# The last stage of a two-layer graph kernel: larger tiles, rows held in SBUF, and scales by ScalarE

## What was changed

The tile of the last stage grows from 896 to 1,024 nodes (`NT` from 7 to 8), so there are 49 tiles. Sixteen tiles of `x1` are held in SBUF instead of eight (the second eight in `hg`, which the gathers of the second layer use only in part), and fourteen of them are loaded ahead of the last sums. VectorE takes the statistics of nine tiles ahead of the loop of `finish`, into a table that keeps them for all nodes. The scale is made by ScalarE, as the exponential of -0.5 times the logarithm of the variance plus epsilon, three tiles ahead of its own normalisation; GpSimd has nothing more to do in this stage. ScalarE normalises seven of a tile's eight rows and VectorE the eighth; the relu moves behind the transpose, to the copy out of PSUM. The loops of SyncE, VectorE and ScalarE are written out.

```diff
--- before.py
+++ after.py
@@ -34,7 +34,7 @@
-NT = 7
+NT = 8
...
+HELD = 16
...
-        minus_half = sb("minus_half", [P, 2 * NT])
+        node_parts = sb("node_parts", [P, NT, 6])
+        node_table = sb("node_table", [P, NN, NT, 2])
+        node_logs = sb("node_logs", [P, NB * J])
+        node_rstd = sb("node_rstd", [P, NB * J])
+        node_nbias = sb("node_nbias", [P, NB * J])
...
@@ -335,6 +337,8 @@
         def piece(t, at, tiles):
             return t[:, at * P:(at + tiles) * P].rearrange("p (k d) -> p k d", d=D)
         n_x = [piece(t, NT * u, NT) for t in big for u in range(4)]
+        n_x += [hg[:, NT * u:NT * (u + 1), :] for u in list(range(SETS * J // NT, AHEAD * 2 * J // NT))
+                + list(range(SETS * J // NT))]
         three_d = lambda t: t[:].rearrange("p a b -> p (a b)")
         l_h = [piece(three_d(m_strip), 0, NT), piece(flat(m_dense), 0, NT)]
 
@@ -353,15 +357,17 @@
         r_picked = [own_sc, a_tok, q_tok, v_tok]
 
         TAIL = (N - (NN - 1) * P * NT) // NT
-        TAIL_ROWS = N - (NN - 1) * P * NT - TAIL * NT
         LOADS = 12
         KEY_LOADS = 6
         FIRST_GATHERS = 11
+        ON_ACT = 7
+        MOMENTS_AHEAD = 9
+        SCALES_AHEAD = 3
         LAST_LEAD = 6
         TYPE_LOADS = 6
         COPIES = 20
         PREP_STEPS = 35
-        CONSTS = 8
+        CONSTS = 7
         SUMS = 4
         ROUNDS = (NB - AHEAD) // AHEAD * AHEAD
 
...
-                if exists(n - 5, NN):
-                    sp.wait_ge(out_ready, ready)
-                    last_store(n - 5, (u + 3) % 4)
+            def load_rows(n):
+                if n >= HELD:
+                    sp.wait_ge(out_ready, n - HELD + 1)
+                sp.dma_start(n_x[n % HELD], node_rows(x1, n)).then_inc(rows_in[n % HELD], 16)
 
             sp.wait_ge(added, 16 * J * NB)
-            for n in range(8):
-                sp.dma_start(n_x[n], node_rows(x1, n)).then_inc(third.loaded[n], 16)
+            for n in range(HELD - 2):
+                load_rows(n)
             sp.wait_ge(added2, 16 * J * NB)
-            for n in range(8):
-                last_body(n, n)
-            with sp.Fori(8, NN - 15, 8) as n:
-                for u in range(8):
-                    last_body(n + u, u)
-            for n in range(NN - 8, NN + 5):
-                last_body(n, n % 8)
+            for n in range(NN + 2):
+                if n < NN:
+                    if n >= 4:
+                        sp.wait_ge(out_stored[n % 4], 16 * (n // 4))
+                    sp.dma_start(l_sum[n % 4], node_rows(agg, n)).then_inc(pair_in[n % 4], 16)
+                if n + HELD - 3 < NN and n > 0:
+                    load_rows(n + HELD - 3)
+                if n >= 2:
+                    sp.wait_ge(out_ready, n - 1)
+                    last_store(n - 2, (n - 2) % 4)
             for u in range(4):
-                sp.wait_ge(out_stored[u], 16 * (NN // 4) + (16 if u == (NN - 1) % 4 else 0))
+                sp.wait_ge(out_stored[u], 16 * len(range(u, NN, 4)))
 
 
         @block.gpsimd
...
@@ -469,25 +467,9 @@
             nc.gpsimd.iota(edge_no[:], [[1, EG]], base=0, channel_multiplier=0).then_inc(const_pool, 1)
             nc.gpsimd.iota(rel_no[:], [[1, R]], base=0, channel_multiplier=0).then_inc(const_pool, 1)
             nc.gpsimd.iota(part_no[:], [[0, 1]], base=0, channel_multiplier=1).then_inc(const_pool, 1)
-            nc.gpsimd.memset(minus_half[:], -0.5).then_inc(const_pool, 1)
             nc.gpsimd.iota(head_no[:], [[1, 4], [0, P]], base=0, channel_multiplier=0).then_inc(const_pool, 1)
             pool.wait_ge(const_pool, CONSTS)
 
-
-            def node_scale(s, n, u):
-                pool.wait_ge(s.var, n + 1)
-                if is_past(n, 2):
-                    pool.wait_ge(s.h, NT * (n - 1))
-                part = slice(NT * u, NT * (u + 1))
-                nc.gpsimd.tensor_tensor(rstd[:, part], var_e[:, part], minus_half[:, part], ALU.pow
-                                        ).then_inc(s.rstd, 1)
-
-            def node_scales(s):
-                node_scale(s, 0, 0)
-                node_scale(s, 1, 1)
-                with pool.Fori(2, NN - 1, 2) as n:
-                    for u in range(2):
-                        node_scale(s, n + u, u)
 
             pool.wait_ge(pads_ready, 1)
             nc.gpsimd.memset(flat(k_blk), 0.0).then_inc(blocks_zero, 1)
@@ -612,45 +593,6 @@
             nc.vector.tensor_tensor(own_edge[:], edge_of_row[:], edge_no[:], ALU.is_equal)
             nc.vector.tensor_tensor(head_cols[:], edge_of_row[0:BR, 0:1].unsqueeze(2).to_broadcast([BR, 4, P]),
                                     head_no[0:BR], ALU.is_equal).then_inc(const_ready, 1)
-
-
-            def node_moments(s, n, u):
-                v = u % 2
-                dve.wait_ge(s.loaded[u], n * 2 + 16 - 2 * u)
-                if is_past(n, 2):
-                    dve.wait_ge(s.bias, n - 1)
-                for k in range(NT):
-                    nc.vector.bn_stats(stats[:, NT * v + k, :], n_x[u][:, k, :]).then_inc(s.stats, 1)
-                here, = counts(dve, NT * (n + 1))
-                dve.wait_ge(const_pool, CONSTS)
-                dve.wait_ge(s.stats, here)
-                for k in range(NT):
-                    nc.vector.bn_aggr(mv[:, NT * v + k, :], stats[:, NT * v + k, :]).then_inc(s.mv, 1)
-                dve.wait_ge(s.mv, NT * (n + 1))
-                nc.vector.tensor_scalar(var_e[:, NT * v:NT * (v + 1)], mv[:, NT * v:NT * (v + 1), 1], EPS, None,
-                                        ALU.add).then_inc(s.var, 1)
-
-            def node_bias(s, n, v):
-                dve.wait_ge(s.rstd, n + 1)
-                if is_past(n, 2):
-                    dve.wait_ge(s.h, NT * (n - 1))
-                part = slice(NT * v, NT * (v + 1))
-                nc.vector.scalar_tensor_tensor(nbias[:, part], mv[:, part, 0], -1.0, rstd[:, part],
-                                               ALU.mult, ALU.mult).then_inc(s.bias, 1)
-
-            def node_body(s, n, u):
-                if exists(n, NN):
-                    node_moments(s, n, u)
-                if exists(n - 1, NN):
-                    node_bias(s, n - 1, (u + 1) % 2)
-
-            def node_pass(s):
-                for n in range(8):
-                    node_body(s, n, n)
...
@@ -1012,26 +954,48 @@
                 rel_body(b, b % SETS)
 
 
-            def finish(n, u):
-                r = l_sum[u % 4]
-                dve.wait_ge(pair_in[u % 4], n * 4 + 16 - 4 * (u % 4))
+            def moments(n):
+                dve.wait_ge(rows_in[n % HELD], 16 * (n // HELD + 1))
+                if n >= 1:
+                    dve.wait_ge(node_moments, NT * n)
+                for k in range(NT):
+                    nc.vector.bn_stats(node_parts[:, k, :], n_x[n % HELD][:, k, :]).then_inc(node_part, 1)
+                dve.wait_ge(node_part, NT * (n + 1))
+                for k in range(NT):
+                    nc.vector.bn_aggr(node_table[:, n, k, :], node_parts[:, k, :]).then_inc(node_moments, 1)
+
+            def biases(n):
+                dve.wait_ge(node_scale, n + 1)
+                nc.vector.scalar_tensor_tensor(node_nbias[:, NT * n:NT * (n + 1)], node_table[:, n, :, 0], -1.0,
+                                               node_rstd[:, NT * n:NT * (n + 1)], ALU.mult, ALU.mult
+                                               ).then_inc(node_bias, 1)
+
+            def normalise(n):
+                if n >= 2:
+                    dve.wait_ge(nT_psum, n - 1)
+                for k in range(ON_ACT, NT):
+                    last = nc.vector.tensor_scalar(l_h[n % 2][:, k, :], n_x[n % HELD][:, k, :],
+                                                   node_table[:, n, k, 0:1], node_rstd[:, NT * n + k:NT * n + k + 1],
+                                                   ALU.subtract, ALU.mult)
+                last.then_inc(h_part, 1)
+
+            def finish(n):
+                r = l_sum[n % 4]
+                dve.wait_ge(pair_in[n % 4], 16 * (n // 4 + 1))
                 dve.wait_ge(nself_psum, n + 1)
-                nc.vector.tensor_tensor(r, n_self_ps(u % 2), r, ALU.add).then_inc(self_added, 1)
+                nc.vector.tensor_tensor(r, n_self_ps(n % 2), r, ALU.add).then_inc(self_added, 1)
                 dve.wait_ge(self_added, n + 1)
-                nc.vector.scalar_tensor_tensor(r, r, 0.0, n_x[u], ALU.max, ALU.add).then_inc(out_ready, 1)
-
-            def last_body(n, u):
-                node_body(third, n, u)
-                if exists(n - 4, NN):
-                    finish(n - 4, (u + 4) % 8)
-
-            for n in range(8):
-                last_body(n, n)
-            with dve.Fori(8, NN - 7, 8) as n:
-                for u in range(8):
-                    last_body(n + u, u)
-            for n in range(NN, NN + 4):
-                last_body(n, n % 8)
+                nc.vector.scalar_tensor_tensor(r, r, 0.0, n_x[n % HELD], ALU.max, ALU.add).then_inc(out_ready, 1)
+
+            for n in range(-MOMENTS_AHEAD, NN):
```

(130 more changed lines are left out.)

## The program it belongs to

```python
def _layernorm(x, axis=-1, eps=1e-05):
    m = jnp.mean(x, axis=axis, keepdims=True)
    v = jnp.var(x, axis=axis, keepdims=True)
    return (x - m) / jnp.sqrt(v + eps)
...
    x = x + _L0_gnn_ref(h, edge_index_t, edge_type_3, ...)      # x1 in the kernel
    h = jnp.maximum(_layernorm(x, axis=-1), 0.0)
    # in _L1_gnn_ref, with x the h above:
        agg = jax.ops.segment_sum(msg, dst, num_segments=num_entities)
        out = agg + x @ self_loop_weight + bias
        return jax.nn.relu(out)
    x = x + _L1_gnn_ref(h, ...)
```

## Baseline

| | us |
|---|---|
| median of 3 runs | 3487.73 |
| the profiled execution's own time | 3490.35 |
| its span in the trace | 3488.2 |
| VectorE busy, whole span | 2901.1 (83%) |
| ScalarE busy, whole span | 2684.3 (77%) |
| TensorE busy, whole span | 2819.7 (81%) |
| first load of `agg` issued | 3221.3 |
| last pass of `finish` ends | 3482.4 |
| last stores of `out` issued | 3482.4 and 3482.8 |
| TensorE, busy from 3280 to 3320 | 27.3 of 40, at a granted clock of 0.87 |

### Profiler output for the unedited kernel

How to read it: one execution, slowest core, us unless ns; L and a number is a source line. 1 busy time by engine, 2 the same in 40 slices (tenths; PEclk the granted TensorE clock), 3 DMA queues, 4 the chain that set the end, 5 groups by cost and what they waited for, 6 DMA issues and landing times. The chain is left out here.

```text
span 3488.2 us, 112174 instructions
## 1 busy us (share of the span) xinstructions
PE 2819.7 (81%) x41360; PEld 2035.1 (58%) x41360; DVE 2901.1 (83%) x7825; ACT 2684.3 (77%) x6427; POOL 2577.1 (74%) x2030
## 2 busy tenths in 40 slices
PE   3799989899898988888886677778787877785776
PEld 2577777777777777767774334434443444343665
DVE  6688888888888888878884688888888888886998
ACT  4688888888888888878884677777777777775776
POOL 7777777787777777777773687888888888886332
PEclk9899999999999999999997899999999999998888
DMA  8644444444444444444443333333333333333787
GB/s 264 182 87 87 82 85 85 85 86 83 85 85 85 86 87 85 80 80 84 85 78 53 77 40 40 41 41 41 41 41 41 40 41 41 41 40 44 258 297 270
DMA packets 356661, 311.77 MB, mean 89 GB/s; under 512 B 61885, under 2 KB 315602, under 8 KB 355897
## 3 DMA queue, kind: packets, MB, share of 16 engines
q0 software_dynamic: 150528, 128.58, 26.2%
q1 hardware_dynamic: 203054, 180.37, 17.2%
q10 hardware_dynamic: 2954, 1.61, 0.2%
HBM read 156.06 MB, written 128.47 MB: 82 GB/s over the span
## 5 line engine op out<-in xcount | busy, mean ns | idle before, releaser
L504 POOL DMA_INDIRECT hg<-in_x,gather_idx x784 | 808.3, 1031 | 238.9 <-issue 237.4
L1496 PE MATMUL psum<-w_rel,hTs 128*128 128x512 f32 x784 | 400.0, 635 | 134.4 <-DVE own_sc L956 100.2
L1496 PE MATMUL psum<-w_rel,hTd 128*128 128x512 f32 x784 | 401.6, 636 | 119.9 <-DVE own_sc L956 90.6
L537 POOL DMA_INDIRECT hg<-x,g_idx x392 | 391.6, 999 | 130.1 <-issue 130.1
L1136 ACT COPY k_blk<-psum 32x1024 f32<-32x1024 f32 x392 | 393.6, 1004 | 73.2 <-PE psum L1330 62.0
L1123 ACT COPY a_blk<-a_turned 32x1024 f32<-32x1024 f32 x392 | 409.0, 1043 | 9.6
L1496 PEld LDWEIGHTS psum<-w_rel,hTs 128*128 128x128 f32 x784 | 137.3, 195 | 319.4 <-DVE own_sc L956 140.4
L1496 PEld LDWEIGHTS psum<-w_rel,hTd 128*128 128x128 f32 x784 | 137.2, 195 | 303.9 <-DVE own_sc L956 131.8
L1380 PE MATMUL psum<-a_blk,vT 128*32 128x128 f32 x6272 | 194.5, 276 | 126.9 <-issue 126.8
L1202 ACT ACTIVATE deviation<-mv,eps_col 128x4 f32<-128x4 f32 x98 | 29.2, 298 | 328.6 <-DVE mv L885 328.6
L1380 PEld LDWEIGHTS psum<-a_blk,vT 128*32 128x32 f32 x6272 | 170.7, 111 | 147.3 <-issue 147.3
(11 more groups left out here) (213 smaller groups left out, 8700.6 us busy)
## 6 DMA issues: line engine op xcount, KB each, us to landing
m_dense<-m_strip SPq DMA_DIRECT2D x1568, 32.0 KB
agg<-b_self SPq DMA_DIRECT2D x98, 256.0 KB
x<-in_x SPq DMA_DIRECT2D x20, 1250.0 KB
hg<-in_x,gather_idx POOLq DMA_INDIRECT x784
k_blk<-x SPq DMA_DIRECT2D x28, 448.0 KB, 3.8
a_blk<-x SPq DMA_DIRECT2D x28, 448.0 KB, 3.9
hg<-x,g_idx POOLq DMA_INDIRECT x392
own_sc<-agg SPq DMA_DIRECT2D x14, 448.0 KB, 4.5
```

Source lines behind the costliest of these rows:

```text
L504: nc.gpsimd.indirect_dma_start(hg[:, 2 * J * v + s, :], None, x, bass.IndirectOffsetOnAxis(ap=gather_idx[:, b, s:s + 1], axis=0)).then_inc ...
L537: nc.gpsimd.indirect_dma_start(hg[:, J * q + j, :], None, x1, bass.IndirectOffsetOnAxis(ap=g_idx[:, J * q + j:J * q + j + 1], axis=0)).the ...
L1496: last = nc.tensor.matmul(y[:, 512 * a:512 * (a + 1)], r_T[u][:, P * j:P * (j + 1)], w_rel[:, 4 * a:4 * (a + 1), :].rearrange("p r o -> p ...
```

## Forecast, written ahead of the run

VectorE was taken to bound the last stage, transfers close behind: 3226 + 201 + 29 + 2.5 = 3458.5 for the last finish against 3482.4, 24 us less, cut to 22 for the transfers; predicted 3466 us, range 3457 to 3479.

## On the chip

Faster: a run takes 1.0% less time than it did.

The changed kernel takes 3457.65 us (median of 6 runs, 3452.51 to 3461.23), against 3490.07 us for the kernel before (6 runs). The ratio is 0.9898, 95% interval 0.9882 to 0.9915: by this ratio 35.6 us faster, between 29.7 and 41.2. The two medians differ by 32.4 us, inside that interval. The forecast was 3466 us and a gain of 22 us.

The account below looks back on a forecast made before the run.

Parts of the forecast that it names:

- The statistics move into the idle time, and the first finish waits only for its rows of `agg`: Start of the last stage: nine tiles' statistics fill VectorE's idle 16 us; first finish at about 3226, a gain of 5.5 us.
- VectorE bounds the stage: Last stage: VectorE, busy 37.7 of 40 us in the kernel before, sets the pace, with the transfers close behind.
- A tile costs VectorE 5.15 us: Last stage, tile of 1,024 nodes: statistics, aggregation, two passes and an estimated 0.35 us for the rest take VectorE 5.15 us.
- 39 periods: Last stage: the tiles during which VectorE still takes statistics, 201 us in all; the last nine tiles carry none, 29 us.
- ScalarE stays under VectorE: Last stage: ScalarE's seven activations plus an estimated 1.6 us for copy, logarithm and exponential take 4.4 us a tile.
- The way to slower: Last stage: ScalarE's chain and VectorE's bias stall each other, 5.5 us a tile, kernel about 3502 us; slower given 0.03.
- The transfers set a floor near 3456, at 296 GB/s: Last stage: 69.7 MB left after the sums need 235 us from 3221 at 296 GB/s, so 3456.
- the floor's 2 us: Last stage: part of the 24 us gain expected lost to the transfers, so 22 us was taken.
- Nothing changes behind the last finish: End of the kernel: what follows the last finish, which ended at 3482.4 before, was claimed to stay the same.

## Looking back

### Why the prediction was right in direction and too small in size

**The main cause.** The last stage, from the first load of `agg` to the end, shrinks from 266.9 to 236.8 us, for two reasons of similar weight, less one loss. First, VectorE stood idle ahead of the last sums, and the statistics of seven more tiles now run there: with VectorE held back after two tiles, the stage took 252.9 us, 16.1 us more. Second, a node takes less time on VectorE: the period per row of a tile falls from 0.666 to 0.617 us, and with only two tiles ahead the stretch from the first load of `agg` to the last store is still 19.6 us shorter than before. The loss is the last store, whose end comes 11.0 us after its issue instead of 5.4 us: cut into 96 and 10 partitions it took 3.2 us, and the stage 229.5 us. The larger tile by itself brings little: with tiles of 896 nodes in the new program the stage took 239.3 us, 2.5 us more. These differences are read from the traces, stage against stage; the variants that ran on one chip differ among themselves in kernel time as in the stage, to about 3 us. What sixteen held tiles, the moved relu and the row that VectorE normalises are worth singly was not measured.

**The statistics move into the idle time, and the first finish waits only for its rows of `agg`: right.** Forecast 4.7 us behind the first load, measured 3.8 us. Nine tiles of statistics are through when the loads go out, and a tenth follows while the rows of `agg` arrive. It hangs on ScalarE making the scales. With GpSimd making them behind its issues of the sums (an addition and a power for each tile), VectorE waited 10.7 us at its first bias and the stage took 9.9 us more, at an unchanged period of 4.933 us.

**VectorE bounds the stage: right.** It is busy 39.45 of 40 us while tiles carry statistics, and its period stays at 4.93 us whether the first pass of `finish` comes 3.8, 13.2 or 20.2 us behind the first load.

**A tile costs VectorE 5.15 us: the step that failed.** It measured 4.933 us; over 39 periods that is 8.5 us. The terms were 1.66 us of statistics, 0.66 of aggregation, 2.49 for the two passes and an estimated 0.35 for the rest (they add up to 5.16). Between starts the rows show 1.67, 0.56, 2.40 and 0.31 us. The aggregation was priced at its busy time before, which holds the end of the last instruction; its successor then waited for that, and now does not. The two passes were priced at their durations, 1.09 us each, times 8/7; but in the new program with tiles of 896 nodes they and their successors start 1.12 and 1.01 us apart, and with 1,024 nodes 1.25 and 1.15, a factor of 1.13. So the period was added up from durations where the distances between starts decide. The period before (4.66 us) held waits that the rewritten program no longer has: with tiles of 896 nodes it needs 4.404 us.

**ScalarE stays under VectorE: right.** Forecast 4.4 us a tile, with 1.6 us estimated for the copy, the logarithm and the exponential; these last 1.02, 0.29 and 0.21 us. In the changed kernel its copies of the transposed tile start 4.03 us apart where it does not yet wait for TensorE (3220.03, 3224.06, 3228.09), and no pass of `finish` waits for its scales. The way to slower, 5.5 us a tile, did not come.

**The transfers set a floor near 3456, at 296 GB/s: wrong.** The 296 GB/s were what VectorE's pace asked for and not what the queues could carry: three moves of 458,752 bytes in a period of 4.66 us are 295 GB/s, three of 524,288 in 4.93 us are 319, which is what the changed kernel shows, and in the first 40 us of its last stage it moves 335 GB/s. Its last pass ended 225.8 us behind the first load of `agg`, where the floor stood at 235. The 2 us taken off for it were not due. Once the first rows are there, transfers show only near the end: in the last nine tiles, without statistics, VectorE waits 0.95 and 2.23 us for rows of `agg`. From the end of the 39 periods to the end of the last pass it took 29.6 us, for 31.5 forecast.

**Nothing changes behind the last finish: wrong, and in the other direction.** Forecast 5.8 us from the end of the last pass, measured 11.0. The last tile has 848 nodes, 106 partitions of eight rows where it was 102 of seven. While its store runs, the DMA share is 0.12, which is two of 16 engines. Cut into 96 and 10 partitions the tail was 7.8 us shorter. The Trainium skill ("DMA: Bandwidth & Descriptors", section "Why a DMA increments its semaphore by 16 and not by 1") says that a transfer runs on the largest number of engines up to 16 that divides the slowest dimension larger than one on both of its sides; 106 gives 2, 102 gives 6 and 96 gives 16. By that rule, the traces agree: the share is 0.12 with 106 partitions, at most 0.35 in any microsecond of the tail with 102, and 0.76 in the first whole one with 96 and 10.

The errors sum up: 0.9 us at the start, 8.5 in the periods, 1.9 behind them, less 5.2 at the end, are 6.1 us; the sum before the floor's 2 us gave 243.0 us for the stage and 236.8 were measured. With those 2 us, 8 of the 13.6 us between the forecast gain of 22 us and the measured 35.6 are accounted for. The rest, 5.5 us, lies ahead of the last stage and is no larger than the interval of the comparison, which reaches from 29.7 to 41.2. Its cause is open: moving the tiles of the kernel before to other addresses gave 3.5 us, and from nothing to 7.7 us by its interval.

### What to carry to other kernels

Where a stage waits for the end of another, look for work in it that needs none of the missing data, and follow its whole chain: one step of that chain queued behind the blocking work (here a scale of 1.5 us on GpSimd) stops all of it. Price a busy engine's period by the distances between starts, and ask of each which wait the new order removes; a bandwidth seen beside a busy engine may be its demand and no limit: divide the bytes of a period by the period. When a tile size changes, look at the shape of the last, partial transfer too.

### What the runs showed of the hardware that was not expected

- A store of 106 partitions and 434 KB ran at 43 GB/s, with a DMA share of 0.12, for about 10 us; cut into 96 and 10 partitions it ended 3.2 us after the last issue.
- Two passes of VectorE of 1.22 us each on 1,024 elements start 1.25 and 1.15 us apart: the statistics, which wait for nothing there, start 0.08 us before the duration shown for the pass ahead of them has passed.
- The last stage repeats within 0.5 us from trace to trace (236.8 and 236.4; 266.9 and 266.5), while its start moves between 3211.6 and 3230.9 us.
